# Attention run in phases of head group and query half, with the first row maxima taken by one operation over two PSUM banks

**Profiler page.** The page is one execution under the profiler, slowest core; times in us unless marked ns, Lnnn a source line. Parts: engine busy times, 40 slices in busy tenths (PEclk is TensorE's granted clock), DMA queues, the critical chain, the costliest instruction groups (busy, mean ns, idle before and its releaser), DMA issues.

```text
span 884.5 us, 11581 instructions
## 1 busy us (share of the span) xinstructions
PE 761.7 (86%) x3400; PEld 465.0 (53%) x3435; DVE 581.5 (66%) x1482; ACT 539.8 (61%) x939; POOL 527.4 (60%) x461
## 2 busy tenths in 40 slices
PE   3899998544999999989779599899989988788897
PEld 2677776433777776666553244444425433226665
DVE  5647458899745647666779688648846874617763
ACT  2888886502888887666464355575563546664665
POOL 4789897312788868766730055446654546565656
PEclk9899999865999999999985599999999998899999
DMA  9100020000000000000051230042041012000000
GB/s 229 32 1 0 1 119 1 0 0 0 1 1 0 1 0 1 1 0 1 0 114 30 60 85 1 2 98 46 1 107 39 1 36 85 1 1 1 13 13 24
DMA packets 18426, 25.35 MB, mean 29 GB/s; under 512 B 5660, under 2 KB 14280, under 8 KB 18120
## 3 DMA queue, kind: packets, MB, share of 16 engines
q1 hardware_dynamic: 17208, 24.60, 10.9%
q10 hardware_dynamic: 1136, 0.14, 0.1%
q0 software_dynamic: 32, 0.00, 0.0%
HBM read 8.35 MB, written 3.67 MB: 14 GB/s over the span
## 4 chain that ended last, share of the span: by engine, by line
PE 52%; DVE 29%; ACT 6%; issue 6%; POOL 4%; DMA 2%; SPq 1%; DVEq 0%; ACTq 0%; POOLq 0%; another core or an unknown queue 0%
PE ps L1048 6%; PE ps L744 5%; PE ps L1060 5%; PE ps L745 5%; PE ps L746 5%; PE ps L1033 4%; DVE work L1849 4%; PE ps L833 4%; PE ps L836 4%; PE ps L834 4%; DVE mc L1855 3%; PE ps L1070 3%; DVE hb L1671 3%; DVE xn L1507 2%; DVE v_sb L1762 2%
## 5 line engine op out<-in xcount | busy, mean ns | idle before, releaser
L661 POOL TENSOR_TENSOR qst<-hb,qst 128x512 fp32r<-128x512 f32 x144 | 187.4, 1306 | 65.1 <-ACT qst L1216 62.6
L1378 ACT ACTIVATE hb<-ps 128x512 f32<-128x512 f32 x256 | 141.4, 597 | 97.6 <-PE ps L1048 88.0
L1216 ACT ACTIVATE qst<-hb 128x512 fp32r<-128x512 f32 x240 | 151.0, 629 | 62.2 <-DVE hb L1671 61.2
L1671 DVE TENSOR_TENSOR hb<-hb,ps 128x512 f32<-128x512 f32 x192 | 130.2, 685 | 74.5 <-ACT hb L1207 34.3
L727 POOL TENSOR_TENSOR acc<-hb 128x512 f32<-128x512 f32 x65 | 82.4, 1287 | 133.1 <-ACT hb L1378 133.1
L661 POOL TENSOR_TENSOR kst<-hb,qst 128x512 fp32r<-128x512 f32 x96 | 124.6, 1307 | 46.8 <-ACT qst L1216 46.5
L1855 DVE TENSOR_REDUCE mc<-ps 128x1 f32<-128x512 f32 x192 | 119.9, 678 | 27.5 <-PE ps L1033 27.4
L1207 ACT ACTIVATE hb<-ps,b1T 128x512 f32<-128x512 f32 x160 | 109.7, 687 | 23.3 <-PE ps L746 22.8
L1048 PE MATMUL ps<-qst,kst 98*128 98x512 f32 x256 | 108.8, 458 | 9.6 <-ACT hb L1378 4.4
L1048 PEld LDWEIGHTS ps<-qst,kst 98*128 98x128 f32 x256 | 47.9, 199 | 97.0 <-ACT hb L1378 62.5
L834 PE MATMUL ps<-qst,kst 128*128 128x512 f32 x240 | 94.4, 393 | 0.0
(11 more groups left out here) (296 smaller groups left out, 1466.7 us busy)
## 6 DMA issues: line engine op xcount, KB each, us to landing
qst<-qk SPq DMA_DIRECT2D x48, 128.0 KB, 2.5
kst<-qk SPq DMA_DIRECT2D x48, 128.0 KB, 2.5
ffn_split<-qst SPq DMA_DIRECT2D x1, 1920.0 KB, 6.0
qst<-ffn_split SPq DMA_DIRECT2D x1, 1920.0 KB, 7.2
x<-in_L_attn_x_dram SPq DMA_DIRECT2D x2, 512.0 KB, 6.4
hb<-in_L_ffn_w_dram SPq DMA_DIRECT2D x1, 1024.0 KB, 9.0
out_dram<-x SPq DMA_DIRECT2D x4, 256.0 KB, 2.3
ffn_split<-kst SPq DMA_DIRECT2D x1, 640.0 KB, 9.1
```

The costliest lines, as they stand in the source:

```text
L661: nc.gpsimd.tensor_tensor(hidden_lo[u % SLOTS], hslot(S, u, True), hidden_hi[u % SLOTS].bitcast(F32), ALU.subtract).then_inc(hid_lo, 1)
L1216: A(hidden_hi[u % SLOTS], hslot(S, u, True), ACT.Copy).then_inc(hid_hi, 1)
L1378: A(probs_of(G * UN + n)[:, j, :], ps[:, at % SC_BANKS, :], ACT.Exp, scale=HD ** -0.5).then_inc(A1.ex, 1)
L1671: V.tensor_tensor(hslot(S, u, True), hslot(S, u, False), ps[:, G_BANKS[f.gate(u) % 2], :], ALU.mult).then_inc(S.gated, 1)
```

**Timings so far.**

| what | value |
|---|---|
| time, median of 3 | 883.88 us |
| time of the profiled execution | 886.27 us |
| its span | 884.5 us, mean granted clock 0.928 |
| PE, DVE, ACT, POOL busy | 86%, 66%, 61%, 60% |
| front maxima, scans of L1849, first and last start | 458.6 and 500.0 us |
| score matmuls L1048, first and last start | 506.2 and 787.7 us |
| copies of the maxima rows (L1365), first and last start | 502.4 and 722.7 us, four of them |
| granted clock 470 to 500 us / 520 to 560 us | 0.50 / 1.00 |
| chain: copy of group 1's maxima (L1864), and first pair of scores after the projections | 559.55 and 588.72 us |

**Computes.**

```python
x = x + _L1_attn_ref(_layernorm(x, axis=-1), Wq, Wkv_down, Wk_up, Wv_up, Wo)

def _L1_attn_ref(x, Wq, Wkv_down, Wk_up, Wv_up, Wo):   # 8 heads of 32, rank 64
    q = (x @ Wq.T).reshape(b, t, N_HEADS, HEAD_DIM)
    kv_latent = x @ Wkv_down.T
    k = (kv_latent @ Wk_up.T).reshape(b, t, N_HEADS, HEAD_DIM)
    v = (kv_latent @ Wv_up.T).reshape(b, t, N_HEADS, HEAD_DIM)
    scores = jnp.einsum('bqhd,bkhd->bhqk', q, k) * scale
    attn = jax.nn.softmax(scores, axis=-1)
    out = jnp.einsum('bhqk,bkhd->bqhd', attn, v)
    return out.reshape(b, t, N_HEADS * HEAD_DIM) @ Wo.T
```

**Modification.** Attention becomes 8 phases (group and query half) of 8 units. Only the 16 tiles of phase 0 stand in front, each reduced by one VectorE maximum over both banks. The 32 halves of each later phase stand beside the phase before, at 5, 5, 5, 5, 5, 4, 3 and 0 to a unit, and its rows go out in the eighth unit: 224 halves and 7 hand-overs beside the scores in place of 192 and 3. The projection steps of batch 1 are spread over units 0 to 23, mostly one to a unit; the output projection of batch 0 is two items in unit 39; the preparation of the last feed-forward stands in units 4 to 15 of group 3. The query operand is laid out by query half, and its rows go out by 2 DMAs a phase.

```diff
-        TILES = HG * KT
+        TILES = HG * TT
...
-        MAX_FROM = {0: 0, 1: 2, 2: 4}
-        MAX_RATE = {0: 5, 1: 5, 2: 6}
...
+        HALF_RATE = (5, 5, 5, 5, 5, 4, 3, 0)
+        STEP_RATE = (1, 1, 0, 0, 1, 1, 1, 2, 1, 0, 0, 0, 1, 1, 1, 1, 0, 0, 0, 0, 1, 1, 1, 1)
+        OUT_UNIT = NG * UN + KT - 1
+
+        def items_of(at):
+
+            p, r = divmod(at, KT)
+            items = []
+            if p + 1 < PHASES:
+                first = sum(HALF_RATE[:r])
+                items += [("half", p + 1, first + k) for k in range(HALF_RATE[r])]
+                if r == KT - 1:
+                    items.append(("rows", p + 1, 0))
+            if at < len(STEP_RATE):
+                first = sum(STEP_RATE[:at])
+                items += [("step", 1, first + k) for k in range(STEP_RATE[at])]
+            if at == OUT_UNIT:
+                items += [("out", 0, 0), ("out", 0, 1)]
+            return items
...
+        ITEM_SLOTS = ((0, 1), (1, 2), (2, 4), (4, 9))
...
             def attend(G):
-                pe.wait_ge(A1.mrow, 16 * MROWS * (G + 1))
                 for n in range(UN):
...
+                    if n % KT == 0:
+                        pe.wait_ge(A1.mrow, 16 * MROW_DMAS * (at // KT + 1))
+                    items = items_of(at)
+                    for j in range(HG):
                         scores(G, n, j)
+                        for item in items[slice(*ITEM_SLOTS[j])]:
+                            beside_scores(item)
...
-            def half_out(i):
-
-                act.wait_ge(A1.mxp, i + 1)
-                if i >= 4:
-                    act.wait_ge(A1.mxr, i - 3)
-                A(hb[:, (i % 4) * CH:(i % 4 + 1) * CH], ps[:, 2 * (i % 4) + 1, :], ACT.Copy).then_inc(A1.mxc, 1)
...
-                dve.wait_ge(A1.mxc, i + 1)
-                if i:
-                    dve.wait_ge(A1.mxr, i)
-                at = TILES - 1 - i
-                V.tensor_tensor_scan(work[:, at:at + CH], hb[:, (i % 4) * CH:(i % 4 + 1) * CH], ps[:, 2 * (i % 4), :],
-                                     LOWEST, ALU.max, ALU.max).then_inc(A1.mxr, 1)
...
+                dve.wait_ge(A1.mxp, i + 1)
+                k, bank = TILES - 1 - i, 2 * (i % 4)
+                V.reduce_max(mc[:, k, 0:1], ps[:, bank:bank + 2, :].rearrange("p b q -> p (b q)"), AX.X).then_inc(A1.mxr, 1)
```

More of the change, by code:

```diff
@@ L54 @@
 MROWS = 2
+MROW_DMAS = 2
 ROWS = KROWS + MROWS
@@ L189, in __init__ @@
                 self.mxp = sem(name + "_mxp")
-                self.mxc = sem(name + "_mxc")
                 self.mxr = sem(name + "_mxr")
@@ L219, in macaron_kernel @@
         spare = sb("spare", [P, 1])
-        TILES = HG * KT
-        work = sb("work", [P, CH + TILES])
+        TILES = HG * TT
+        work = sb("work", [P, CH])
         mc = sb("mc", [P, TILES, 2])
@@ L278, in macaron_kernel @@
                      *(hb[:, k * CH:(k + 1) * CH] for k in (8, 9))]
-        qst = [sb(f"qst{g}", [P, HG, T], F32R) for g in range(NG)]
+        qst = [sb(f"qst{g}", [P, QC, HG, CH], F32R) for g in range(NG)]
         kst = [sb(f"kst{g}", [P, HG, T], F32R) for g in range(NG)]
@@ L286, in macaron_kernel @@
         ps = ctx.enter_context(nc.psum_tensor("ps", [P, 8, CH], F32))
-        q0, q1, k0, k1 = (t[:, :, :].rearrange("p j t -> p (j t)") for t in (*qst, *kst))
+        q0, q1, k0, k1 = (*(t[:, :, :, :].rearrange("p c j t -> p (c j t)") for t in qst),
+                          *(t[:, :, :].rearrange("p j t -> p (j t)") for t in kst))
         f1_hi, f1_lo, f1_dn_hi, f1_dn_lo = (*(q0[:, k * W1:(k + 1) * W1] for k in range(3)), k0[:, W0:W0 + W1])
@@ L416, in macaron_kernel @@
         READ_HALVES = 2
[L418 to L421, removed]
+        BESIDE_LAST = {4: ("stats0",), 7: ("norm0",), 8: ("tr0", "xh0", "xl0"), 9: ("router0", "lg0", "stats1"),
+                       10: ("lt0", "sg0"), 11: ("rank0", "order0", "norm1"), 12: ("pair0",),
+                       13: ("comb0", "parts0", "ct0", "ce0"), 14: ("tr1", "xh1", "xl1"), 15: ("router1", "lg1")}
         def beside_unit(S, u, steps, nxt, far):
@@ L438, in macaron_kernel @@
         HALVES = 2 * TILES
-        PAIRS = NB * NG * UN // 2
-        MAX_FROM = {0: 0, 1: 2, 2: 4}
-        MAX_RATE = {0: 5, 1: 5, 2: 6}
[L442 to L447, removed]
+        UNITS = NB * NG * UN
+        PHASES = UNITS // KT
+        PAIRS = UNITS // 2
         SC_BANKS = 3
         MAX_BANKS = (6, 7, 3)
[L450 to L461, removed]
+        HALF_RATE = (5, 5, 5, 5, 5, 4, 3, 0)
[15 more added lines that the diff above has]
+            return items
+        ITEMS = [item for at in range(UNITS) for item in items_of(at)]
+        BANK_OF = {item: MAX_BANKS[k % 3] for k, item in enumerate(ITEMS)}
+        ITEM_SLOTS = ((0, 1), (1, 2), (2, 4), (4, 9))
         def probs_of(at):
@@ L469, in pair_sum, with maxima_before @@
             return pair_sums[(HG * pair + j) % len(pair_sums)]
[L471 to L476, removed]
+        def maxima_before(p):
+            return TILES + (p - 1) * HALVES if p else 0
         def project_bank(b, m):
-            return MAX_BANKS[m % 3] if b else (6 + m) % 8
+            return BANK_OF["step", 1, m] if b else (6 + m) % 8
         @block.sync
@@ L527, in _ @@
                 for g in range(NG):
-                    if b or g:
-                        sp.wait_ge(A1.mxr, maxima_before(NG * b + g))
+                    if g and b == 0:
+                        sp.wait_ge(A1.mxr, TILES - TT + 1)
                     if b:
@@ L537, in _ @@
                             dst = slice(HD * r, HD * r + HD)
-                            sp.dma_start(qst[g][dst, j, :].bitcast(F32), qkv[rows, 0, qs, g, :].bitcast(F32)).then_inc(A1.stg[j], 16)
+                            sp.dma_start(qst[g][dst, :, j, :].bitcast(F32),
+                                         qkv[rows, 0, qs, g, :].rearrange("d (c q) -> d c q", c=QC).bitcast(F32)).then_inc(A1.stg[j], 16)
                             sp.dma_start(kst[g][dst, j, :].bitcast(F32), qkv[rows, 1, ks, g, :].bitcast(F32)).then_inc(A1.stg[j], 16)
@@ L731, in _ @@
                 add_pair(pair)
-                if pair == PAIRS - 8:
+                if pair == PAIRS - 6:
                     pow_ln(F1B, 0)
-                if pair == PAIRS - 6:
+                if pair == PAIRS - 4:
                     pow_ln(F1B, 1)
@@ L969, in _, with step_read @@
             pe.wait_ge(A0.xu, 3)
+            def step_read(b, m):
+                if m < 2:
+                    pe.wait_ge(A1.xl, 2 * b + m + 1)
+                elif m < 12:
+                    pe.wait_ge(A1.lo, 10 * b + m - 1)
+                else:
+                    pe.wait_ge(A1.hi, 14 * b + m - 1)
             def project_step(b, m):
                 bank = project_bank(b, m)
[L975 to L983, removed]
+                if b == 0 and m >= 8:
+                    step_read(b, m - 8)
+                if b and m == 4:
+                    for j in range(HG):
+                        pe.wait_ge(A1.stg[j], 16 * 6 * 2)
                 kind, i = divmod(m - 4, 4)
@@ L986, in project_step @@
                 o = ps[:, bank, :]
-                if b and m == 0:
-                    pe.wait_ge(A1.mte, 2)
                 if m < 2:
@@ L1011, in max_tile @@
             def max_tile(i):
-                j, qt = divmod(TILES - 1 - i, KT)
-                if qt == KT - 1:
+                j, qt = divmod(TILES - 1 - i, TT)
+                if qt == TT - 1:
                     pe.wait_ge(A1.stg[j], 16 * 6)
@@ L1018, in max_tile, with bank_read @@
                 for half in range(2):
-                    last = mm(ps[:, 2 * (i % 4) + half, :], qst[0][0:KROWS, j, qt * P:(qt + 1) * P],
+                    last = mm(ps[:, 2 * (i % 4) + half, :], qst[0][0:KROWS, 0, j, qt * P:(qt + 1) * P],
                               kst[0][0:KROWS, j, half * CH:(half + 1) * CH], start=True, stop=True)
                 last.then_inc(A1.mxp, 1)
-            def max_half(G, i):
+            def bank_read(item):
+                k = ITEMS.index(item)
+                if k < 3:
+                    pe.wait_ge(A1.mte, 1)
+                    return
+                kind, a, i = ITEMS[k - 3]
+                if kind == "half":
+                    pe.wait_ge(A1.mxr, maxima_before(a) + i + 1)
+                elif kind == "rows":
+                    pe.wait_ge(A1.mte, a + 1)
+                elif kind == "step":
+                    step_read(a, i)
+                else:
+                    pe.wait_ge(A1.xu, i + 1)
@@ L1025, in max_half @@
+            def max_half(p, i):
+                G, qc = divmod(p, QC)
                 g, half = G % NG, i % 2
-                j, qt = divmod(TILES - 1 - i // 2, KT)
-                if qt == KT - 1 and half == 0:
+                j, k = divmod(TILES - 1 - i // 2, TT)
+                if qc == 0 and k == TT - 1 and half == 0:
                     pe.wait_ge(A1.stg[j], 16 * 6 * (G + 1))
[L1029 to L1032, removed]
@@ L1033, in max_half @@
```

(155 more changed lines are left out.)

**Estimate beforehand.** The prediction took VectorE to set the pace in front of the first scores and TensorE beside them. Its terms, -23 + 5 + 14 - 5 + 1 - 2 = -10 us, gave 874 us, with 864 to 883 expected.

**Outcome.** The kernel now needs 4.1% less time.

The changed kernel takes 847.82 us, median of 4 runs (846.33 to 851.16), against 885.14 us for the kernel before on the same chip: a ratio of 0.959, 95% interval 0.9574 to 0.9607. That is 37.3 us less.

What follows compares the result with a forecast made beforehand.

Steps and rivals of the forecast that it cites:

- The front, -23 us: Before the first scores: 16 tiles left at 1.25 us each, 20 us in place of 43, a gain of 23 us.
- 32 more halves, +5 us: Beside the scores: 32 more halves at 0.21 us add 7 us, the eleven units with six halves go; net +5 us.
- Hand-overs from three to seven, +14 us: Beside the scores: four added hand-overs at 3.5 us each, VectorE catching up through the falling rate (4, 3, 0); +14 us.
- the falling clock: At the hand-overs: TensorE's clock falls in the wait if VectorE reaches the last half late; no term in the sum.
- Spreading the projections: Beside the scores: spread projection matmuls fill TensorE without waits between projection, copy and next bank; -5 us.
- The preparation of the last feed-forward: In the last phase: this preparation is packed later; +1 us.
- The staging of group 1's operands: Staging of group 1 no longer holds the first halves; -2 us.
- The strongest way to the other side: Seven hand-overs at 5.1 us or more, last feed-forward's steps adding 10 us: about 890 us; chance of slower 0.09.

**Why the prediction was right in direction and wrong in size.**

The main cause of the measured gain, 885.14 to 847.82 us, is the front: 16 of 32 tiles left the stretch before the first scores, in which they hold up everything. With the 16 tiles put back as repeats the kernel took 869.30 us, and the stretch from the first product to the first score grew by 18.1 us. The new maximum adds to it: alone in the old kernel, with 32 tiles, it brought 7.3 us, 0.2 us a tile. The rest is 12.5 us gained between first and last score, where the prediction, 874 us in all, had a loss of 13 us. That is where it went wrong.

Some words are needed for it. A group is 4 heads of one batch, and a phase one query half of a group. A unit is the work on one tile of 128 keys for 512 queries and 4 heads; its time is taken from its first score matmul to that of the next unit. A hand-over is the place where the row maxima for the next group (old kernel, three times) or phase (changed kernel, seven times) are finished by VectorE, transposed by TensorE and sent on by DMA.

**What bounds the kernel.** The prediction said VectorE in front and TensorE beside the scores. That held. The tiles in front followed VectorE at 1.34 us before and 1.13 us after, and two units with five half maxima beside each took 8.03 us before and 8.04 us after.

**The front, -23 us.** Measured -25.2 us (49.3 to 24.1 us from first product to first score). The step taken was 1.25 us for a maximum over 1024 columns, about twice the 0.63 us of one over 512, as TensorE at half clock would not be much faster. The maxima came 1.13 us apart, less than the 1.26 of two single ones. TensorE kept up at a granted clock of 0.50, with a product of two matmuls per 1.13 us. A further 1.9 us of the profiled difference lies ahead of the front, where the two kernels do the same work and executions differ by as much.

**32 more halves, +5 us.** A half is the maximum over half a tile, made beside the scores of an earlier unit. A plain unit, with nothing beside it, takes 2.97 us (two take 5.93). Over that, the units with halves cost 43.4 us for 192 halves before, and at 0.21 us each 224 halves cost about 47 us after: about +3. This is an estimate from the starts of the score matmuls; the step held.

**Hand-overs from three to seven, +14 us. This step failed.** It said that one hand-over costs TensorE 3.6 us for the maxima and 1.5 us for the rows' transfer, and that each of four more would cost 3.5 us. It took the wait as a property of a hand-over. In the trace the wait had a part that can be taken away: VectorE's cast and copy of a 128x32 tile took 1.16 and 1.18 us at each of three hand-overs and 0.18 us at the fourth place, in front of the first scores, where GpSimd was idle. The trace had both and I did not ask why so small a copy takes so long. Each had been started just behind the start of an addition of GpSimd on SBUF operands and ended with it. In the changed kernel the last unit ahead of a hand-over has three halves in place of four and the rows are made directly behind them, so cast and copy run before GpSimd's next additions, in 0.17 us each at all seven. The prediction had counted on this lighter load to let VectorE catch up, but not on the collision that it avoids; that the order came out so was luck, at four hand-overs by 0.13 to 0.15 us. The hand-over unit and the one ahead of it took 7.24 us, against 5.93 us for a plain pair; before, the hand-over unit alone took 8.32 us. So three hand-overs at about 5.4 us over a plain unit, 16 us together, became seven at about 0.7 us beyond the price of their halves: about -11 in place of +14 us, a miss of 25 us. These two sums are estimates from the starts of the score matmuls.

That the collision with GpSimd made a hand-over dear was shown from both sides. In the old kernel, with only GpSimd held back until the rows were made, cast and copy took 0.18 us and the kernel 876.93 in place of 885.25 us, and the hand-over unit 5.41 in place of 8.32 us. In the changed kernel, with the rows made 0.6 us later, the cast again took 1.27 us at four of seven hand-overs and the kernel 861.75 us in place of 847.82; with GpSimd held back as well it took 852.82 us. So 8 to 9 us of the miss are shown by runs. The rest is the accounting above: what the 1.0 us between 5.41 us and the 4.40 us of the changed kernel's unit owes to fewer columns, fewer halves ahead of it or a shorter transfer was not tried by itself.

The Trainium skill, "SBUF — State Buffer", section "Who interferes with whom", states that a copy or cast of VectorE can take a port pair that it shares with GpSimd, exclusively and for a whole instruction, and that the one issued first blocks the other. This case's traces agree: the cast ended with the addition ahead of it, and took 1.27 us for 16 columns as it took 1.16 for 32. The same section states that a VectorE reduction never contends on this chip. That agrees too: three half maxima, which read PSUM, took 1.89 us in all, 0.63 each, beside a GpSimd addition.

**A second term was missing: the clock.** The prediction named the falling clock as a danger only, and had it fall in the wait. In the old kernel it stayed at 1.00 in the wait of 3.15 us and fell behind it, at all three hand-overs: a mean of 0.57 from 648 to 652 us, and eight matmuls of the weighted sums in 1.73 us in place of 0.99. Behind waits of 2.44 us, in the changed kernel with the rows made late, it fell too, to 0.57 over 4 us. Behind waits of 0.79 us in the changed kernel, and of 1.17 us at two of three hand-overs of the old one with GpSimd held back, it stayed at 2.4 GHz; at the third, 1.18 us for the maxima and 1.24 us for the transfer stood 4 us apart, and it fell. That the clock is what the held additions brought beyond cast and copy fits the second hand-over, whose unit got 2.9 us shorter, 2.0 of them in the two operations, but was not tried by itself.

**The smaller terms.** Spreading the projections was put at -5 us, from 29 us for the three units that held them, with a hand-over among them. By the same count over plain units they cost 13.6 us before, that hand-over left out at 5.4, and 11.8 us after, so about -2. The preparation of the last feed-forward was put at +1 us: the excess over plain units fell from 13.4 to 10.6 us, -3, so packing it later cost nothing. The staging of group 1's operands, put at -2 us, shows in the first unit only, 4.63 to 4.18 us. The sum of these terms, -1.9 - 25.2 + 3 - 11 - 2 - 3, is -40 us against -39.6 in the profiled spans; the last four are estimates.

**The strongest way to the other side**, to about 890 us, assumed seven hand-overs at 5.1 us or more, with VectorE late and the clock falling. Late rows do cost nearly that: with the rows made 0.6 us later one hand-over unit took 7.48 us in place of 4.40, 4.5 us over a plain one, with the granted clock at 0.57 behind the wait. The condition, VectorE late, was not met in the changed kernel.

**What to carry to other kernels.**

Before a wait is multiplied by how often it will occur, take it apart down to the single instructions, and compare each with the same instruction elsewhere in the trace: a copy of 32 columns at 1.18 us in one place and 0.18 us in another asks for a reason. Here it was a collision with GpSimd; 0.6 us decided whether it came about, and holding GpSimd until the copy was made removed it. An order that comes about by 0.15 us and that no wait keeps can be lost by the next change. Work that stands in front of a pipeline at the price of the whole chip is worth moving beside it even if the total grows: here 16 tiles in front cost 18 us, and the 32 halves that replace them beside the scores about 7 at 0.21 us each. A wait of TensorE is dearer than its length where the clock falls behind it, as it did behind waits of 2.44 and 3.15 us.

**What the runs showed of the hardware beyond what was expected.**

- A VectorE cast or copy of 128x16 or 128x32 elements in SBUF takes 0.17 to 0.18 us, and 1.15 to 1.27 us when it starts just behind the start of a GpSimd addition of 128x512 float32; a tensor_scalar in the same chain, begun 0.08 us before the addition, took 0.18 us. VectorE's 128x512 product of two SBUF operands (L1901) took 1.25 us beside such additions and 0.69 us without.
- One maximum over 1024 columns in two PSUM banks takes 1.21 us and starts every 1.13 us; over 512 columns in one bank it is 0.63 us.
- Waits of TensorE of 3.15 and 2.44 us were followed by a lower granted clock (0.57 over 4 us), a single one of 0.79 or 1.17 us was not.
